# A four-layer graph kernel: counts stored a step later, attributes on 90 partitions, the tanh block behind the third tile, the fourth layer's scaling on ScalarE

## The diff under test

In the first pass the counts of a group are stored one step later on the Sync queue, so that one more group's loads stand ahead of the store; the edge attributes lie as 90 rows of 128 in SBUF instead of 128 rows of 90, and `emb_pack` is arranged on the host for it. In the second pass VectorE does the third tile's products before the tanh block, and ScalarE copies the gate after the middle part of `xs`. In the fourth pass two multiplications by the first harmonic move from VectorE to ScalarE, as ten operations a group done a step earlier, into double buffers.

```diff
-EMB_COLS = (EMB1 + EMB3) * T
+EMB_ROWS = (EMB1 + EMB3) * T
...
-        emb = [sb(f"emb{s}", [P, EMB_COLS]) for s in range(UNROLL)]
-        emb_rest = sb("emb_rest", [P, EMB_COLS])
-        emb_parts = [sb(f"emb_parts{s}", [P, SPLIT, EMB_COLS], BF16) for s in range(UNROLL)]
+        emb = [sb(f"emb{s}", [EMB_ROWS, P]) for s in range(UNROLL)]
+        emb_rest = sb("emb_rest", [EMB_ROWS, P])
+        emb_parts = [sb(f"emb_parts{s}", [EMB_ROWS, SPLIT, P], BF16) for s in range(UNROLL)]
...
-                if g := at(2):
+                if g := at(3):
                     s = g.slot(UNROLL)
                     sp.wait_ge(count_moved, g.times(len(PIECES), len(PIECES)))
...
-                        act.dma_start(pick(a["emb_parts"][layer].rearrange("g s e n -> g s (e n)"), k).rearrange("s (p c) -> p s c", p=P),
-                                      emb_parts[s][:, :, at_col:at_col + rows * T]).then_inc(emb_out[s], 16)
-                        at_col += rows * T
+                        act.dma_start(pick(a["emb_parts"][layer].rearrange("g s e n -> g s (e n)"), k).rearrange("s (r c) -> r s c", c=P),
+                                      emb_parts[s][first:first + rows * T, :, :]).then_inc(emb_out[s], 16)
+                        first += rows * T
...
-        x16 = sb("x16", [P, T, 16])
-        sv = sb("sv", [P, T, 3, MUL3])
+        x16 = [sb(f"x16_{s}", [P, T, 16]) for s in range(2)]
+        sv = [sb(f"sv{s}", [P, T, 3, MUL3]) for s in range(2)]
...
                     vec.tensor_mul(dots[:], v8, spread(sh[:, :, 1:4], [P, T, 8, 3], 2)).then_inc(dots_ready, 1)
-                    vec.tensor_mul(x16[:, :, 0:8], gs[:, :, 0:8], sh[:, :, 0:1].to_broadcast([P, T, 8]))
-                    vec.tensor_mul(sv[:].rearrange("p t k u -> p t u k"), v8, sh[:, :, 0:1].unsqueeze(3).to_broadcast([P, T, 8, 3]))
                     done(dve, dots_ready, g)
-                    vec.tensor_reduce(x16[:, :, 8:16], dots[:], AX.X, ALU.add).then_inc(x_ready, 1)
+                    vec.tensor_reduce(x16[s2][:, :, 8:16], dots[:], AX.X, ALU.add).then_inc(x_ready, 1)
                     done(dve, x_ready, g)
+                    done(dve, scaled, g)
...
+                if g := at(1):
+                    s2 = g.slot(2)
+                    gs, sh = rows[g.slot(UNROLL)], harm[g.slot(UNROLL)]
+                    arrived(act, loaded, g, LOADS)
+                    arrived(act, gathered, g, GATHERED)
+                    wait_count(act, w_used, g.times(len(BANKS), -len(BANKS)))
+                    for t in range(T):
+                        nc.scalar.mul(x16[s2][:, t, 0:8], gs[:, t, 0:8], sh[:, t, 0:1])
+                        last = nc.scalar.mul(sv[s2][:, t, :, :].rearrange("p k u -> p u k"), gs[:, t, 8:32].rearrange("p (u k) -> p u k", k=3), sh[:, t, 0:1])
+                    last.then_inc(scaled, 1)
...
+                if g := at(3):
+                    tile_products(g, 2)
                 if g := at(4):
...
                     vec.scalar_tensor_tensor(gate[s2][:], bent[s2][:], TANH_GAIN, spread(weight[s][:], [P, T, 16], 2),
                                              ALU.mult, ALU.mult).then_inc(gate_ready, 1)
-                if g := at(3):
-                    tile_products(g, 2)
...
-                    done(act, gate_ready, g)
-                    free(act, w.acc_ready, g, 2)
-                    nc.scalar.copy(msg[s2][:, :, SUM1:SUM1 + 8], gate[s2][:, :, 0:8]).then_inc(gate_copied, 1)
                 if g := at(2):
                     s2 = g.slot(2)
                     done(act, rest_ready, g)
                     nc.scalar.copy(xs[s2][:, :, 1, :], rest[s2][:]).then_inc(mid_ready, 1)
+                if g := at(4):
+                    s2 = g.slot(2)
+                    done(act, gate_ready, g)
+                    free(act, w.acc_ready, g, 2)
+                    nc.scalar.copy(msg[s2][:, :, SUM1:SUM1 + 8], gate[s2][:, :, 0:8]).then_inc(gate_copied, 1)
```

More of the change, by code:

```diff
@@ L1312, in step @@
                     done(act, emb_low, g)
-                    at_col = 0
+                    first = 0
                     for layer, rows in EMB.items():
-                        act.dma_start(pick(a["emb_parts"][layer].rearrange("g s e n -> g s (e n)"), k).rearrange("s (p c) -> p s c", p=P),
-                                      emb_parts[s][:, :, at_col:at_col + rows * T]).then_inc(emb_out[s], 16)
-                        at_col += rows * T
+                        act.dma_start(pick(a["emb_parts"][layer].rearrange("g s e n -> g s (e n)"), k).rearrange("s (r c) -> r s c", c=P),
+                                      emb_parts[s][first:first + rows * T, :, :]).then_inc(emb_out[s], 16)
+                        first += rows * T
             pipeline(act, step)
@@ L1450, in window_pass_3 @@
         gathered = [sem(f"gathered{s}") for s in range(UNROLL)]
+        scaled = sem("scaled")
         dots_ready, x_ready, w_used, red_ready, vout_ready, msg_ready, h_mm, ht_ready, w_mm, weights_in, weights_ready = (
@@ L1513, in step @@
                         vec.tensor_mul(prods[:, t0:t1, :].rearrange("p t (w u) -> p t w u", u=16),
-                                       pw[:, :, 0:128].rearrange("p t (w u) -> p t w u", u=16), spread(x16[:, t0:t1, :], [P, n, 8, 16], 2))
+                                       pw[:, :, 0:128].rearrange("p t (w u) -> p t w u", u=16), spread(x16[s2][:, t0:t1, :], [P, n, 8, 16], 2))
                         vec.tensor_mul(prodt[:, t0:t1, :].rearrange("p t (w u) -> p t w u", u=8),
@@ L1519, in step @@
                                                   spread(pw[:, t - t0, 192:256].rearrange("p (w u) -> p w u", u=8), [P, 3, 8, 8], 1),
-                                                  spread(sv[:, t, :, :], [P, 3, 8, 8], 2))
+                                                  spread(sv[s2][:, t, :, :], [P, 3, 8, 8], 2))
                         last.then_inc(w_used, 1)
@@ L2160 @@
         "emb8": columns(edge_attr_8),
-        "emb_pack": c(np.concatenate([columns(edge_attr_10).reshape(G, P, EMB1 * T), columns(edge_attr_8).reshape(G, P, EMB3 * T)], axis=2)),
+        "emb_pack": c(np.concatenate([columns(edge_attr_10), columns(edge_attr_8)], axis=1).reshape(G, EMB_ROWS, P)),
         "weight": c(np.asarray(edge_weight).reshape(G, P, T)),
```

## What the kernel has to compute

```python
h = relu(layernorm(x)); x = x + (1 + eps) * h + segment_sum(relu(h[src] + edge_attr_32), dst)
# layer 1: weights from emb, spherical harmonics, tanh gates
h = relu(layernorm(x)); w = (relu(emb10 @ W1) @ W2).reshape(E, 7, 16, 8)
s_act, gates = 1.593 * tanh(s_out), 1.593 * tanh(g_out)          # contractions of h[src], h[dst], y1, w
x = x + segment_sum(concat([s_act, gates * v_out]) * norm, dst)
# layer 2: the mean over neighbours, weighted by degree
h = relu(layernorm(x)); n = rsqrt(1 + deg); x = x + n * (segment_sum((n * h)[src], dst) + n * h)
# layer 3
h = relu(layernorm(x)); s1, v1 = h[src][:, :8], h[src][:, 8:].reshape(E, 8, 3); s2, v2 = edge_attr_4[:, 0], edge_attr_4[:, 1:4]
w = (relu(edge_attr_8 @ fc_w1) @ fc_w2).reshape(E, 4, 8, 8)
out_s = einsum(s1 * s2, w[:, 0]) + einsum(v1, v2, w[:, 1])
out_v = einsum(s1, w[:, 2], v2) + einsum(v1 * s2, w[:, 3])
x = x + segment_sum(concat([out_s, out_v]), dst) / sqrt(E / N)
```

## Where the time went without the edit

| | |
|---|---|
| median of 3 runs | 16552.12 us (16552.08 to 16561.18) |
| profiled execution: its own time, and its span | 16546.53 us, 16544.7 us |
| busy, share of the span | PE 72%, PEld 55%, VectorE 74%, ScalarE 50%, GpSimd 58% |
| 3000 to 4000 us (first pass): busy us | PE 490, VectorE 643, ScalarE 466, GpSimd 637; DMA share 0.84 |
| 8000 to 9000 us (second pass): busy us | PE 862, VectorE 803, ScalarE 723, GpSimd 574; DMA share 0.20 |
| 14000 to 15000 us (fourth pass): busy us | PE 854, VectorE 957, ScalarE 402, GpSimd 707; DMA share 0.16 |

### Profiler output for the unedited kernel

One profiled execution on the slowest core, in us unless ns is written; L12 is line 12 of the kernel. 1 busy time (PEld: TensorE's weight loads), 2 busy tenths in 40 slices (PEclk: granted clock), 3 DMA queues, 4 the chain that ended last, 5 costly groups with the idle time before them and its releaser, 6 DMA issues. The chain is left out here.

```text
span 16544.7 us, 411731 instructions
## 1 busy us (share of the span) xinstructions
PE 11913.1 (72%) x107469; PEld 9087.8 (55%) x108092; DVE 12240.4 (74%) x29166; ACT 8238.1 (50%) x23805; POOL 9536.0 (58%) x10157
## 2 busy tenths in 40 slices
PE   1544444444445888888888888886778888888888
PEld 1444444444444666666666666665456666666666
DVE  5666666666665888888888887883039999999998
ACT  0444444444443777777777777771014444444443
POOL 3666666666664555555555555550027777777775
PEclk7666666666666999999999999997989999999999
DMA  3888888888883111111111111114951111111111
GB/s 92 108 106 107 106 106 105 107 106 107 106 107 53 32 32 32 32 32 32 32 32 32 32 32 31 32 32 185 407 199 24 24 24 24 24 24 24 24 24 23
DMA packets 3048983, 1153.54 MB, mean 70 GB/s; under 512 B 2631873, under 2 KB 2993198, under 8 KB 3047249
## 3 DMA queue, kind: packets, MB, share of 16 engines
q1 hardware_dynamic: 2236554, 930.37, 29.0%
q0 software_dynamic: 312320, 178.52, 8.6%
q10 hardware_dynamic: 500000, 43.28, 3.1%
HBM read 767.02 MB, written 383.38 MB: 70 GB/s over the span
## 5 line engine op out<-in xcount | busy, mean ns | idle before, releaser
L1351 POOL DMA_INDIRECT w_rows<-table,w_idx x9375 | 8951.5, 955 | 3819.7 <-issue 2875.8
L1576 PE MATMUL w_p_w<-w_w,w_ht 128*128 128x256 f32 x12500 | 2867.6, 384 | 547.0 <-DVE w_prodv L1518 547.0
L1333 PE MATMUL w_p_deg<-w_hot_lo,w_hot_row 128*128 128x196 bf16 x6250 | 1831.2, 340 | 1657.3 <-DVE w_hot_lo L1278 1579.5
L1576 PEld LDWEIGHTS w_p_w<-w_w,w_ht 128*128 128x128 f32 x12500 | 2325.3, 190 | 1047.2 <-DVE w_prodv L1518 746.6
L1147 ACT ACTIVATE w_dist<-row_iota,w_negrel 128x32 f32<-128x32 f32 x9375 | 2178.4, 311 | 446.6 <-issue 427.7
L1307 ACT CAST w_counts<-w_p_count 128x784 bf16<-128x784 f32 x1875 | 1248.2, 706 | 2042.8 <-PE w_p_count L1334 2018.2
L1787 DVE TENSOR_TENSOR w_prod<-w_p_xe,w_he 128x512 f32<-128x512 f32 x3125 | 2130.9, 682 | 166.7 <-PE w_p_xe L1930 145.2
L1547 ACT ACTIVATE w_ht<-w_p_h 128x640 f32<-128x640 f32 x1250 | 811.6, 701 | 2497.9 <-PE w_p_h L1568 2497.9
L1334 PE MATMUL w_p_count<-w_hot_lo,w_hot_row 128*128 128x196 bf16 x6250 | 1839.3, 340 | 0.0
L1333 PEld LDWEIGHTS w_p_deg<-w_hot_lo,w_hot_row 128*128 128x128 bf16 x6250 | 843.3, 135 | 1789.2 <-issue 1706.6
L1953 PE MATMUL w_p_sgt<-w_prod,w_wc 128*32 128x128 f32 x25000 | 1397.5, 297 | 83.7 <-ACT w_sgt L1863 83.0
(11 more groups left out here) (210 smaller groups left out, 20484.5 us busy)
## 6 DMA issues: line engine op xcount, KB each, us to landing
counts<-w_counts SPq DMA_DIRECT2D x1250, 245.0 KB
d_rows<-counts SPq DMA_DIRECT2D x388, 784.0 KB
w_rows<-table,w_idx POOLq DMA_INDIRECT x9375
w_rel_row<-rel_row SPq DMA_DIRECT2D x625, 120.0 KB
w_edge<-e SPq DMA_DIRECT2D x625, 80.0 KB
w_idx<-src SPq DMA_DIRECT2D x1875, 2.5 KB
w_negrel<-negrel SPq DMA_DIRECT2D x1875, 2.5 KB
w_nodes<-split SPq DMA_DIRECT2D x1875, 2.0 KB
```

The source lines that it names most:

```text
L1333: nc.tensor.matmul(p_deg[:], hot_row[s2][:, b, :], hot_lo[s2][:, b, :], start=False, stop=False, skip_group_check=True)
L1351: pool.indirect_dma_start(out=rows[:, t, :], out_offset=None, in_=table[0:N, :], in_offset=bass.IndirectOffsetOnAxis(ap=idx[:, t:t + 1], a ...
L1576: last = nc.tensor.matmul(p_w[:, t * 256:(t + 1) * 256], ht[g.slot(2)][:, k, t * P:(t + 1) * P], w2[:, k, :], start=k == 0, stop=k == 1)
```

## Timing with the edit

Run time went down by 5.8%.

The kernel after takes 15604.7 us (median of 8 runs, 15595.33 to 15615.81), the kernel before 16558.79 us in the same runs: a ratio of 0.9423, 95% interval 0.9413 to 0.9434, or 954 us less. The forecast was 15960 us, between 15760 and 16240 us, so the direction was right and the gain was larger than the range allowed. The profiled execution's span is 15594.8 us, 949.9 us less than before.

A forecast was written before the change was run, and what follows sets the result against it. Four edge passes run one after another, the first paced by GpSimd's gathers, the second held by TensorE's gate wait, the fourth bound by VectorE; 16552 - 600 + 100 - 90, about 15960 us, between 15760 and 16240 us.

The forecast's parts named there:

- I keep a part of the wait: First pass: index wait of 1.3 us a group not counted as wholly gone, as transfers grow denser; 6.5 us a group taken.
- The term: First pass: group falls from 7.45 to 6.5 us as the index load stops waiting behind the counts' store; about 600 us gained.
- it delays the gate, and with it TensorE, by about 0.2 us: 100 us lost: Second pass: third tile's products put before the tanh block delay the gate and TensorE about 0.2 us; 100 us lost.
- The two scalings: Fourth pass, VectorE: multiplications seeming to cost 0.19 and 0.37 us overlap; moving them saves some 0.15 us, 90 us gained.
- The strongest way to be slower: First pass gains nothing from denser transfers, gate costs 0.3 us a group, fourth pass gives 50 us: about 16690 us; slower 0.04.

## Afterwards

### Why the prediction was right in direction and too small

The kernel became 954 us faster; 590 us were forecast (600 - 100 + 90). By passes the gain was 739, 101 and 113 us, so the forecast missed 139 us in the first pass, 201 in the second and 23 in the fourth. The main cause is the first pass, 739 us of it, and there the end of GpSimd's wait for gather indices: in 1000 us it waited 176.4 us for them before and 12.8 us after, and the group fell from 7.43 to 6.29 us, near the 6.1 us that five gathers of 1.23 us had been read to need.

**First pass: right mechanism, two things missed.** The prediction took GpSimd's gathers as the pacemaker and the index load, queued behind the counts' store, as what held them. That is what the trace after shows: the Sync queue's wait at the store fell from 271.2 to 111.9 us in 1000, and the index wait with it. The step that was mis-sized is "I keep a part of the wait". It kept 0.4 us a group in hand because the transfers would grow denser; they grew lighter, from 0.84 to 0.68 of the engines at 127 GB/s instead of 106. The term was 600 us and measured 739. It had put the gain to the store's place and counted the attributes' larger pieces only as a help. With the store moved alone the first pass took 795 us less and kept 80.5 us of index wait in 1000, its transfers at a share of 1.25; with the attributes on 90 partitions alone it took 704 us less and kept 90.9 us; with both it took 1016 us less (all three against an unchanged pass of 5120 us with 232.1 us of index wait and a share of 1.00, in the same comparisons). The store a step later lets the load be issued earlier: its gather followed 9.1 us after the issue instead of 7.9, in groups that waited, and GpSimd still waited less. The attributes' larger pieces make the load land sooner: 5.6 us. Both end in the same wait. That is why their gains do not add: the gathers' own pace is the floor.

How pieces on ScalarE's queue slow Sync's: with 290 packets a group instead of 790 on the one, the other's packets took 25.7 ns instead of 36.3; with the attributes' layout changed alone they took 26.0 ns instead of 47.5 in the same comparisons. Number, size and partitions of the pieces changed together there, and it is not shown which of them counts. The Trainium skill, "DMA: Bandwidth & Descriptors", section "Issuing engines are not separate DMA queues", says that transfers from all issuing engines run on the same 16 DMA engines and interleave; the trace agrees, by these two numbers. Its section "Why small descriptors are slow (HBM only)" puts a fixed cost on each packet and descriptor; the fall in packets goes with that, but no run here parts the fixed cost from the queueing.

**Second pass: the loss was real, the sign of the sum was wrong.** The step that failed is "it delays the gate, and with it TensorE, by about 0.2 us: 100 us lost". The delay came: the common step grew from 9.17 to 9.33 us, 0.16 x 625 = 99 us. But the forecast held TensorE's clock fixed, without a reason. Before, it fell to half behind the wait for the gate in many steps, and 143 of 624 took over 10.2 us; after, 18 did. The pass took 101 us less, so the clock gave back about 200 (against two other executions of the unchanged pass, of 5945 and 5964 us, it would be 160 to 180). The new order alone, in the kernel before, gave a pass of 5884.2 us, the same as in the full change. But the old order with a useless multiplication of 128x48 ahead of the tanh block, and a step of 9.28 us, also dropped to 38 such steps and a pass of 5929 us; with one of 128x240 it had 178 and 6415 us. So the gain came with the timing that the step happened to get, and the new order is not needed for it: that part of the gain is luck. Why one timing keeps the clock and another does not stays open. The Trainium skill, "TensorE: Matmul & The Clock Gate", section "A second HAM failure mode: psum-queue depth-cycling", tells of short pauses between groups of matmuls that let the clock swing between its levels; this trace agrees: with a pause of 1.01 us in the mean, once in a step, the clock fell in 143 of 624 steps. It shows besides that a longer pause can be followed by fewer falls (1.12 us: 18) or by more (1.31 us: 178).

**Fourth pass: right in mechanism, a little small.** The two scalings show 0.19 and 0.37 us of busy time, but the forecast took their overlap and the hidden wait of the reduction into account and came to 0.15 us a group, 90 us. The reduction now starts 0.32 us after the dot products instead of 0.52, and the first product 0.02 us later behind it: 0.18 us, 111 to 113 us. The ten operations on ScalarE, some 0.3 us each and overlapping, show no cost: ScalarE went from 402 to 737 us busy in 1000 and VectorE stayed at 950 to 957.

**The strongest way to be slower** rested on denser transfers delaying the indices. That did not happen with both parts; with the store alone the transfers did grow denser, to a share of 1.25 from 1.00, and the load landed later after its issue, but the wait for it still fell from 232.1 to 80.5 us.

### What to carry to other kernels

When an engine's idle time is a wait for a transfer, price its queue and the other queues' small pieces together, and take the engine's own pace as the floor for any sum of cures: two changes that each remove most of a wait do not add. Read what an operation is worth from the starts of its neighbours and not from its busy time. Where TensorE's granted clock is a little below full in a pass that TensorE bounds, count the long steps before and after; a gain may hang on the step's timing alone and go with the next edit.

### What the runs showed of the hardware that was not expected

- An idle multiplication of 128x48 on VectorE in each step made the kernel faster, 0.9958 (0.9941 to 0.9976), as TensorE's granted clock rose from 0.96 or 0.97 to 0.98 in the second pass; one of 128x240 lowered it to 0.91 and cost 2.4%.
- Fewer and larger packets on one queue went with quicker packets on another queue: 36.3 to 25.7 ns in the full change, 47.5 to 26.0 with that edit alone.
- The same code of the first pass took 4842 us in one profiled execution and 5118 to 5126 us in three others, with the index wait at 176.4 and, in one of them, 232.1 us in 1000; with both changes it took 4103 and 4104 us, so the change also took that difference away.
